# A software pipeline over four steps becomes one over six, with the order of all tasks in a step rewritten

## The chip, the cores and the metric

The kernel runs on one core of one Trainium2 chip. The metric is device time in microseconds (us) of one execution. Five engines matter: TensorE (PE in the rows; PEld is its weight load), VectorE (DVE), ScalarE (ACT), GpSimd (POOL) and SyncE (SP), which here only issues DMAs. Each engine works off its own list of instructions strictly in order; between engines there are only semaphores.

## The reference

The layer is a linear attention with a gated delta rule, followed by a mixture of experts. Cut to what is computed:

```python
x = x + attn(layernorm(x));  x = x + moe(layernorm(x))          # x: 1 x 2048 x 256

def attn(x):                                                     # 16 key heads, 32 value heads, 128 wide
    q, k, v, z = split(x @ W_qkvz.T);  b, a = split(x @ W_ba.T)
    q, k, v = silu(causal_conv4(q, k, v))
    beta, g = sigmoid(b), -exp(A_log) * softplus(a + dt_bias)
    q, k = l2norm(q), l2norm(k)                                  # each key head serves two value heads
    for t in tokens:                                             # state: 128 x 128 for each value head
        state = state * exp(g[t])
        state += outer(k[t], beta[t] * (v[t] - k[t] @ state))
        core[t] = q[t] @ state
    core = rmsnorm(core) * (1 + norm_w) * silu(z)
    return core @ W_out.T

def moe(x):                                                      # 8 experts, best 2, capacity 640
    probs = softmax(x @ Wg);  gates, experts = top2(probs)
    return combine(gates, relu(dispatch(x) @ w1) @ w2)
```

## The kernel before, in words

The program has three parts. Part one normalises x, transposes it into `x_hi` + `x_lo` (two roundings of one fp32 value) and makes the gates. Part two is the attention. Part three does the routing (eight rounds over pairs of token tiles) and the experts.

Part two is cut into 64 iterations: 16 key heads times 4 groups of 512 tokens; a group is 4 chunks (`c`) of 128 tokens, and each key head has two value heads (`r`). The token-by-token recurrence is done chunkwise, so one iteration consists of these tasks:

- projection of q, k and two v (`pe_project` 0 to 3, L460, six matmuls each), copied out by `act_raw`; convolution by `pool_taps` (L535 to L542, the first two taps) and `dve_conv` (L550, the other two); silu by `act_tanh` and `dve_silu` (L564); transposes by `pe_ktrans` (L595), `pe_qtrans` and `pe_vtrans`; norms by ACT's squares and `pool_norms`; products `pe_kk` (L693) and `pe_qk`;
- the decay matrix: `pool_gm` (L587) makes `g_m`, `pe_decay` 0 and 1 (L714) multiplies it, `act_decay` takes the exponential;
- the inverse of a unit triangular 128x128 matrix for each of 8 units, in ten PE stages `pe_inv` 1 to 10, on 32x32 blocks first (L858, L884), then on 64x64 (L888 to L898). Between every two stages DVE or ACT must work on the result: after stage 6 `dve_inv6` (L802, L805), after stage 7 `dve_inv7` (L813), after stage 8 `act_inv8` (L834, L836). Before stage 1 stand `dve_at` (L732), `act_blk` (L820), `dve_inv0` (L767) and a transpose (L771);
- the scan over the chunks: for each, `pe_ks` (L922), `dve_resid` (L940), `pe_tr` (L948), `act_u`, `pe_ktu` (L974), `dve_state` (L990), and beside it `pe_qs` (L931), `act_oq`, `pe_au` (L984), `dve_o` (L999);
- the gate branch `pe_z` (L460), `act_ztanh`, `dve_z`; then `pe_ot` (L1034), `dve_gate`, `pe_out` (L1058) and `dve_acc`.

The tasks of several iterations are interleaved by hand. A step works on up to four iterations at once: `i1` is projected, `i2` is convolved, transposed and inverted, `i3` is scanned and `i4` is gated and put out. `pe_step`, `act_step`, `dve_step`, `pool_step` and `sp_step` are the written lists of tasks of one step, one for each engine, and `steps` writes them out 67 times (three to fill, three to drain). All lists are cut at the same place, so that each of the four stages of an iteration starts and ends within one step. Eight PSUM banks are shared by fixed roles (`bank[0]` for projections, `bank[4]` for the inverse, and so on), so the written order must also keep their users apart.

Outside part two, `rounds` gives round 0 as plain code and the others as a hardware loop.

Of the kernel before, what the change touches and what calls it, by code (L numbers as in the profile page):

```python
# [86 lines left out]
def rounds(eng, n):  # L87

    yield 0
    with eng.Fori(1, n) as i:  # L90
        yield i
# [226 lines left out]
def part2(nc, scope, sem, sb, bank, env):  # L318
# [750 lines left out]
    def sp_step(sp, i1, i2, i3, i4):  # L1069
        if i4:  # L1070
            sp_wout(sp, i4)
        if i1:
            sp_weights(sp, i1)
        if i3:
            sp_zweights(sp, i3)

    def pe_step(pe, i1, i2, i3, i4):
        if i2:
            pe_decay(pe, i2, 0)
            pe_decay(pe, i2, 1)  # L1080
        if i4:
            pe_ot(pe, i4, 0)
        if i2:
            pe_ktrans(pe, i2)
        if i3:
            pe_ks(pe, i3, 0, 0)
            pe_ks(pe, i3, 0, 1)
            pe_qs(pe, i3, 0)
        if i2:
            pe_qtrans(pe, i2)  # L1090
# [3 lines left out]
        if i1:  # L1094
            pe_project(pe, i1, 0)
# [3 lines left out]
        if i2:  # L1099
            pe_vtrans(pe, i2, 0)  # L1100
        if i3:
            pe_ks(pe, i3, 1, 0)
            pe_ks(pe, i3, 1, 1)
        if i4:
            pe_ot(pe, i4, 1)
        if i3:
            pe_tr(pe, i3, 1, 0)
            pe_tr(pe, i3, 1, 1)
        if i2:
            pe_vtrans(pe, i2, 1)  # L1110
            pe_qk(pe, i2)
        if i3:
            pe_au(pe, i3, 0)
        if i2:
            pe_kk(pe, i2)
        if i3:
            pe_ktu(pe, i3, 1, 0)
            pe_qs(pe, i3, 1)
            pe_ktu(pe, i3, 1, 1)
        if i4:  # L1120
            pe_out(pe, i4, 0, i2)
        if i3:
            pe_au(pe, i3, 1)
            pe_ks(pe, i3, 2, 0)
            pe_ks(pe, i3, 2, 1)
        if i1:
            pe_project(pe, i1, 1)
        if i3:
            pe_qs(pe, i3, 2)
            pe_tr(pe, i3, 2, 0)  # L1130
            pe_tr(pe, i3, 2, 1)
# [6 lines left out]
        if i4:  # L1138
            pe_out(pe, i4, 1, i2)
        if i2:  # L1140
            pe_inv(pe, i2, 3)
        if i1:
            pe_project(pe, i1, 3)
        if i2:
            pe_inv(pe, i2, 4)
        if i3:
            pe_ktu(pe, i3, 2, 0)
            pe_au(pe, i3, 2)
            pe_ktu(pe, i3, 2, 1)
        if i2:  # L1150
            pe_inv(pe, i2, 5)
        if i3:
            pe_z(pe, i3, 0, i1)
            pe_ks(pe, i3, 3, 0)
            pe_ks(pe, i3, 3, 1)
        if i2:
            pe_inv(pe, i2, 6)
            pe_inv(pe, i2, 7)
        if i3:
            pe_qs(pe, i3, 3)  # L1160
            pe_tr(pe, i3, 3, 0)
            pe_tr(pe, i3, 3, 1)
        if i2:
            pe_inv(pe, i2, 8)
        if i3:
            pe_ktu(pe, i3, 3, 0)
            pe_ktu(pe, i3, 3, 1)
            pe_au(pe, i3, 3)
        if i2:
            pe_inv(pe, i2, 9)  # L1170
        if i3:
            pe_z(pe, i3, 1, i1)
        if i2:
            pe_inv(pe, i2, 10)

    def act_step(act, i1, i2, i3, i4):
        if i2:
            act_decay(act, i2, 0)
        if i1:
            act_wsplit(act, i1, 0)  # L1180
            act_wsplit(act, i1, 1)
        if i2:
            act_decay(act, i2, 1)
            act_ksquares(act, i2)
        if i3:
            act_u(act, i3, 0, 0)
            act_u(act, i3, 0, 1)
        if i2:
            act_kkeep(act, i2)
            act_qsquares(act, i2)  # L1190
        if i1:
            act_raw(act, i1, 0)
        if i3:
            act_oq(act, i3, 0)
            act_u(act, i3, 1, 0)
            act_u(act, i3, 1, 1)
            act_oq(act, i3, 1)
        if i1:
            act_wsplit(act, i1, 2)
            act_wsplit(act, i1, 3)  # L1200
        if i3:
            act_zsplit(act, i3, 0)
        if i2:
            act_blk(act, i2)
        if i1:
            act_raw(act, i1, 1)
        if i3:
            act_u(act, i3, 2, 0)
        if i2:
            act_pw1(act, i2)  # L1210
        if i3:
            act_oq(act, i3, 2)
            act_zsplit(act, i3, 1)
        if i2:
            act_pw2(act, i2)
        if i1:
# [19 lines left out]
        if i3:
            act_osquares(act, i3, 3)
        if i2:
            act_inv9(act, i2)
        if i1:  # L1240
            act_tanh(act, i1, 2)
        if i3:
            act_ztanh(act, i3, 1)
        if i1:
            act_tanh(act, i1, 3)
        if i2:
            act_inv10(act, i2)

    def dve_step(dve, i1, i2, i3, i4):
# [8 lines left out]
        if i1:
            dve_wsplit(dve, i1, 1)
        if i3:  # L1260
            dve_state(dve, i3, 0, 0)
            dve_state(dve, i3, 0, 1)
            dve_resid(dve, i3, 1, 0)
            dve_resid(dve, i3, 1, 1)
        if i2:
            dve_v(dve, i2, 0)
        if i4:
            dve_gate(dve, i4, 1)
        if i2:
            dve_v(dve, i2, 1)  # L1270
            dve_qkm(dve, i2)
        if i3:
            dve_o(dve, i3, 0)
        if i2:
            dve_at(dve, i2, 0)
            dve_at(dve, i2, 1)
            dve_at(dve, i2, 2)
            dve_at(dve, i2, 3)
        if i3:
            dve_state(dve, i3, 1, 0)  # L1280
            dve_state(dve, i3, 1, 1)
            dve_o(dve, i3, 1)
        if i1:
            dve_wsplit(dve, i1, 2)
        if i3:
            dve_resid(dve, i3, 2, 0)
            dve_zsplit(dve, i3, 0)
            dve_resid(dve, i3, 2, 1)
        if i2:
            dve_inv0(dve, i2)  # L1290
            dve_blk(dve, i2)
            dve_inv1(dve, i2)
        if i1:
            dve_wsplit(dve, i1, 3)
        if i4:
            dve_acc(dve, i4, 0)
        if i2:
            dve_inv2(dve, i2)
        if i1:
            dve_conv(dve, i1, 0, 2)  # L1300
            dve_conv(dve, i1, 0, 3)
        if i2:
            dve_inv3(dve, i2)
        if i1:
            dve_conv(dve, i1, 1, 2)
        if i2:
            dve_inv4(dve, i2)
        if i1:
# [546 lines left out]
```

## Time and profile before

| | us |
|---|---|
| median of 3 runs (3013.09 to 3015.5) | 3013.61 |
| the profiled execution | 3014.06 |
| its span, first to last instruction | 3012.3 |
| PE busy / PEld / DVE / ACT / POOL | 2732.8 / 2238.4 / 2064.4 / 1490.7 / 1708.6 |

Part one takes the first 70 us or so, part two ends near 2552 us, the routing near 2667 us, and the experts with the gathering of their rows take the rest. A busy time says how long instructions stood in an engine; for PE the ends of matmuls are modelled, so neighbours overlap in the rows, and what one task really costs PE is read from the start of one to the start of the next. A bracket behind a row is the idle time of the engine before it and what ended it.

### The profile page before, as it was taken

How to read it: one execution, taken by the hardware profiler on the slowest of the kernel's cores; microseconds unless marked ns; L12 is line 12 of the kernel's file. 1: busy time of each engine (PE TensorE's matmuls, PEld its weight loads, DVE VectorE, ACT ScalarE, POOL GpSimd, SP SyncE). 2: the span in 40 equal slices, each digit the busy share in tenths (PEclk: the TensorE clock that was granted, in tenths of full speed). 3: DMA queues.
4: the chain of work that ended last, by engine and by line, in shares of the span. 5: the costliest groups of instructions: out<-in, count | busy, mean ns of one | idle time of the engine just before them, and what ended most of it. 6: DMA issues, size and time to landing. Idle time of an engine off the chain costs nothing. (4 is left out here: it accounts for less than half of the span.)

```text
span 3012.3 us, 107706 instructions
## 1 busy us (share of the span) xinstructions
PE 2732.8 (91%) x43962; PEld 2238.4 (74%) x43962; DVE 2064.4 (69%) x4693; ACT 1490.7 (49%) x4367; POOL 1708.6 (57%) x2484
## 2 busy tenths in 40 slices
PE   4699999999999999999999999999999998359993
PEld 2488888888888888888888888888878886337772
DVE  3578778787878787888878887888777775401112
ACT  2355555555555555555555555555555553101110
POOL 3666666666666666666666666666666662330004
PEclk9799999999999999999999999999999999579996
DMA  2000000000000000000000000000000000212323
GB/s 105 11 10 6 13 6 13 6 13 6 13 6 13 6 13 6 13 6 13 6 13 6 13 6 13 6 13 6 13 6 13 6 6 9 89 70 93 106 73 92
DMA packets 44108, 70.94 MB, mean 24 GB/s; under 512 B 3952, under 2 KB 32752, under 8 KB 42992
## 3 DMA queue, kind: packets, MB, share of 16 engines
q1 hardware_dynamic: 35312, 50.59, 5.2%
q0 software_dynamic: 3072, 8.39, 0.8%
q8 instruction: 343, 5.62, 0.8%
q10 hardware_dynamic: 5248, 5.24, 0.5%
q14 instruction: 133, 1.09, 0.1%
HBM read 47.44 MB, written 16.78 MB: 21 GB/s over the span
## 5 line engine op out<-in xcount | busy, mean ns | idle before, releaser
L629 POOL TENSOR_SCALAR k_p<-k_ss 128x4 f32<-128x4 f32 x64 | 12.3, 193 | 538.9 <-ACT junk L613 538.9
L490 ACT ACTIVATE raw<-bank 128x512 f32<-128x512 f32 x256 | 152.2, 594 | 232.4 <-PE bank L460 232.4
L1058 PE MATMUL bank<-gated,wo_sb 128*128 128x512 f32 x512 | 248.8, 609 | 0.9 <-issue 0.9
L955 ACT ACTIVATE u_sb<-bank,k_g 128x128 f32<-128x128 f32 x512 | 167.8, 367 | 151.9 <-PE bank L984 139.3
L587 POOL TENSOR_TENSOR g_m<-upto,g_hl 128x1024 fp32r<-128x1024 f32 x128 | 240.6, 1899 | 2.5 <-POOL g_hl L581 0.4
L460 PE MATMUL bank<-x_hi,w_hi 128*128 128x512 f32 x512 | 226.8, 443 | 9.5 <-DVE w_lo L440 7.2
L990 DVE SCALAR_TENSOR_TENSOR state<-state,gate,bank 128x128 f32<-128x128 f32 x512 | 158.7, 340 | 106.6 <-PE bank L974 105.3
L965 ACT ACTIVATE o_q<-bank,q_e 128x128 f32<-128x128 f32 x512 | 159.8, 367 | 142.9 <-PE bank L931 142.9
L940 DVE SCALAR_TENSOR_TENSOR resid<-bank,gate,v_n 128x128 f32<-128x128 f32 x512 | 156.9, 344 | 78.4 <-PE bank L922 43.5
L1814 POOL DMA_INDIRECT y_g<-expert_rows,get_u x32 | 30.5, 954 | 310.1 <-DMA expert_rows<-y_sb 300.6
L460 PE MATMUL bank<-x_hi,w_lo 128*128 128x512 f32 x512 | 202.6, 396 | 0.0
L460 PE MATMUL bank<-x_lo,w_hi 128*128 128x512 f32 x512 | 202.4, 395 | 0.0
L550 DVE SCALAR_TENSOR_TENSOR v_s<-raw,conv_w,v_s 128x512 f32<-128x512 f32 x256 | 195.3, 763 | 4.6 <-POOL v_s L542 2.3
L664 POOL TENSOR_SCALAR k_d<-k_n,gate 128x128 f32<-128x128 f32 x512 | 197.4, 406 | 0.0
L974 PE MATMUL bank<-u_sb,k_d 128*128 128x128 f32 x1024 | 190.1, 288 | 1.7 <-ACT u_sb L955 1.7
L542 POOL TENSOR_TENSOR v_s<-v_s,tap 128x512 f32<-128x512 f32 x128 | 185.6, 1450 | 10.7
L540 POOL TENSOR_SCALAR tap<-raw,conv_w 128x512 f32<-128x512 f32 x256 | 179.2, 700 | 0.0
L550 DVE SCALAR_TENSOR_TENSOR k_s<-raw,conv_w,k_s 128x512 f32<-128x512 f32 x128 | 173.4, 1354 | 1.2 <-POOL k_s L542 1.2
L1011 ACT ACTIVATE junk_o<-o_s 128x256 f32<-128x256 f32 x256 | 106.3, 415 | 128.5 <-DVE o_s L999 121.3
L922 PE MATMUL bank<-state,k_s 128*128 128x128 f32 x1024 | 162.7, 281 | 0.5 <-DVE state L990 0.5
L931 PE MATMUL bank<-state,q_s 128*128 128x128 f32 x1024 | 162.5, 281 | 0.4 <-DVE o_s L999 0.4
L984 PEld LDWEIGHTS bank<-u_sb,attn 128*128 128x128 f32 x1024 | 139.7, 192 | 30.9 <-issue 30.9
(264 smaller groups left out, 8086.2 us busy)
## 6 DMA issues: line engine op xcount, KB each, us to landing
w_sb<-w SPq DMA_DIRECT2D x16, 1024.0 KB, 8.7
w_sb<-w_heads SPq DMA_DIRECT2D x16, 512.0 KB, 4.0
slot_rows<-oacc SPq DMA_DIRECT2D x5, 1024.0 KB, 8.1
d_sb<-slot_rows SPq DMA_DIRECT2D x8, 640.0 KB, 10.7
expert_rows<-y_sb ACTq DMA_DIRECT2D x8, 640.0 KB, 9.1
w_sb<-w_heads SPq DMA_DIRECT2D x16, 256.0 KB, 3.0
wo_sb<-w_out SPq DMA_DIRECT2D x16, 256.0 KB, 2.6
x_all<-x SPq DMA_DIRECT2D x4, 512.0 KB, 5.2
```

The costliest lines, as they stand in the source:

```text
L460: last = pe.matmul(bank[0][:, :], w[:, t, cols], x[:, t, tokens], start=(n == 0), stop=(n == len(terms) - 1))
L540: pool.tensor_scalar(tap1[:, :], raw[:, j, 1:1 + GT], conv_w[:, j, 1:2], 1.0, ALU.mult, ALU.mult).then_inc(s["tap1_done"], 1)
L542: pool.tensor_tensor(conv_out(it, j), conv_out(it, j), tap1[:, :], ALU.add).then_inc(s["taps_done"], 1)
L550: dve.scalar_tensor_tensor(out=conv_out(it, j), in0=raw[:, j, k:k + GT], scalar=conv_w[:, j, k:k + 1], in1=conv_out(it, j), op0=ALU.mult, ...
L587: pool.tensor_tensor(g_m[:, n, :, :], upto[:, :].unsqueeze(1).to_broadcast([P, NU, T]), g_hl[:, n, g_of(it) * NU:(g_of(it) + 1) * NU].unsq ...
L664: last = pool.tensor_scalar(k_d[:, ring(it, 2), c, r, :], k_n[:, c, :], gate2[:, 0, g_of(it) * GC + c, r:r + 1], 1.0, ALU.mult, ALU.mult)
L922: pe.matmul(scan_cols(r, 0), keys(it, c), state[:, r, :], start=True, stop=True).then_inc(s["ks_ready"], 1)
L931: last = pe.matmul(bank[7][:, r * T:(r + 1) * T], q_s[:, ring(it, 4), c * T:(c + 1) * T], state[:, r, :], start=True, stop=True)
L955: act.activation(u_sb[:, r, :], scan_cols(r, 1), ACT.Copy, scale=k_g[:, ring(it, 2), c, r:r + 1]).then_inc(s["u_ready"], 1)
L965: last = act.activation(o_q[:, r, :], bank[7][:, r * T:(r + 1) * T], ACT.Copy, scale=q_e[:, ring(it, 2), c, r:r + 1])
L974: pe.matmul(scan_cols(r, 2), k_d[:, ring(it, 2), c, r, :], u_sb[:, r, :], start=True, stop=True).then_inc(s["ktu_ready"], 1)
L1058: last = pe.matmul(bank[2 + m][:, :], wo_sb[:, r, m * P:(m + 1) * P], gated[:, r, :], start=(r == 0), stop=(r == RV - 1))
```

## The change

The diff changes no task's arithmetic. A step is now called with six iterations, `i1` to `i6`, of which the same iteration is `i2` one step later, and so on; a task that stood late in a step may now stand early in the next one, under the next name. All five lists are written anew in that way, each engine's list being cut at another place. `steps` writes 69 of them. `dve_gate` gains a wait for `dve_z`, which now stands behind it in the list of a step. `rounds` and the loop over pairs of experts on SP become plain Python loops, so no hardware loop is left.

```diff
 def rounds(eng, n):
-    yield 0
-    with eng.Fori(1, n) as i:
-        yield i
+    yield from range(n)
...
+        wait(dve, s["z_done"], it, RV, r + 1)
         wait(dve, s["ot_ready"], it, RV, r + 1)
...
-    def pe_step(pe, i1, i2, i3, i4):
+    def pe_step(pe, i1, i2, i3, i4, i5, i6):
...
+        if i3:
+            pe_inv(pe, i3, 6)
+        if i2:
             pe_decay(pe, i2, 1)
...
+        if i3:
+            pe_inv(pe, i3, 7)
...
-    def pool_step(pool, i1, i2, i3, i4):
+    def pool_step(pool, i1, i2, i3, i4, i5, i6):
+        if i4:
+            pool_attn(pool, i4)
         if i2:
             pool_gsplit(pool, i2)
+        if i6:
+            pool_rr(pool, i6)
+        if i3:
+            pool_taps(pool, i3, 3)
...
     def steps(eng, step):
...
-        for h in range(NK - 1):
-            for k in range(NG, 2 * NG):
-                step(eng, (h, k), (h, k - 1), (h, k - 2), (h, k - 3))
...
+        for n in range(NIT + 5):
+            if n == 3 and step is dve_step:
+                dve.wait_ge(env["slots_zeroed"], 16 * env["NZERO"])
+            step(eng, *((0, n - d) if 0 <= n - d < NIT else None for d in range(6)))
...
-            with sp.Fori(1, NE // 2) as e2:
+            for e2 in range(1, NE // 2):
```

PE, in the middle of part two, from stage 6 of an inverse (`bank<-blk,pt`) to the first matmuls of stage 8 (`left,right`). Here `left,a_t` is stage 7, `state,q_s` is `pe_qs`, `resid,inv_t` is `pe_tr` and `g_m,after_r` is half of `pe_decay`. Before:

```order
L922 MATMUL bank<-state,k_s 128x128 x2
L858 MATMUL bank<-blk,pt 32x32 x32
L884 MATMUL bank<-left,a_t 32x32 x16
L931 MATMUL bank<-state,q_s 128x128 x2
L948 MATMUL bank<-resid,inv_t 128x128 x2
L888 MATMUL bank<-left,right 64x64
L889 MATMUL bank<-right,left 64x64
```

And the same place in the changed kernel:

```order
L920 MATMUL bank<-state,k_s 128x128
L856 MATMUL bank<-blk,pt 32x32 x32
L712 MATMUL bank<-g_m,after_r 128x512 x2
L882 MATMUL bank<-left,a_t 32x32 x16
L946 MATMUL bank<-resid,inv_t 128x128
L929 MATMUL bank<-state,q_s 128x128 x2
L946 MATMUL bank<-resid,inv_t 128x128
L886 MATMUL bank<-left,right 64x64
L887 MATMUL bank<-right,left 64x64
```

Half of the decay product of the following iteration has moved in between stages 6 and 7, which stood side by side.

PE, the next place, from the last matmul of stage 8 to the first two of stage 9 (`pw,a_t` and `right,left`); `u_sb,k_d` is `pe_ktu`, `u_sb,attn` is `pe_au` and `ident,k_s` is `pe_ktrans`. Before:

```order
L889 MATMUL bank<-right,left 64x64
L974 MATMUL bank<-u_sb,k_d 128x128 x2
L984 MATMUL bank<-u_sb,attn 128x128 x2
L893 MATMUL bank<-pw,a_t 64x64
L894 MATMUL bank<-right,left 64x64
```

In the changed kernel:

```order
L887 MATMUL bank<-right,left 64x64
L972 MATMUL bank<-u_sb,k_d 128x128 x2
L593 MATMUL bank<-ident,k_s 128x128 x4
L982 MATMUL bank<-u_sb,attn 128x128 x2
L891 MATMUL bank<-pw,a_t 64x64
L892 MATMUL bank<-right,left 64x64
```

The transposes of k of the following iteration have moved in between stages 8 and 9.

POOL, at the start of part two, around the first `pool_gm` (`g_m<-upto,g_hl`). Before, it stands behind the taps of all four projections, of which the last is seen here:

```order
L535 TENSOR_SCALAR v_s<-raw,conv_w 128x512
L540 TENSOR_SCALAR tap<-raw,conv_w 128x512
L542 TENSOR_TENSOR v_s<-v_s,tap 128x512
L579 CAST g_hl<-gates 128x32
L581 TENSOR_TENSOR g_hl<-gates,g_hl 128x32
L587 TENSOR_TENSOR g_m<-upto,g_hl 128x1024 x2
L572 COPY gate<-gates 128x96
```

In the changed kernel:

```order
L577 CAST g_hl<-gates 128x32
L579 TENSOR_TENSOR g_hl<-gates,g_hl 128x32
L506 COPY conv_w<-conv_all 128x16
L512 MEMSET raw 128x3 x4
L585 TENSOR_TENSOR g_m<-upto,g_hl 128x1024 x2
L533 TENSOR_SCALAR q_s<-raw,conv_w 128x512
L538 TENSOR_SCALAR tap<-raw,conv_w 128x512
L540 TENSOR_TENSOR q_s<-q_s,tap 128x512
```

Both halves of `g_m` now stand in front of the first taps.

## Rows read from the trace of the kernel before

**Rows 1.** Stretches: length, busy PE, PEld, DVE, ACT, POOL; clock, DMA share, GB/s.

```profile
1400.00:1600.00 200.00, 195.51 (x3492) 160.00 (x3494) 159.61 (x360) 115.99 (x344) 132.68 (x196) 1.00 0.03 9
2700.00:2800.00 100.00, 100.00 (x428) 79.36 (x427) 13.86 (x29) 15.84 (x37) 0.00 (x0) 1.00 0.32 103
```

**Rows 2.** Timeline of PE over one step of part two: start, duration, instruction, [idle before].

```profile
1000.58 0.75 PE L858 MATMUL bank<-blk,pt 32*32 32x32 f32 x64
1001.86 0.69 PE L884 MATMUL bank<-left,a_t 32*32 32x32 f32 x32 [0.53 <-DVE left L802]
...
1003.03 0.61 PE L948 MATMUL bank<-resid,inv_t 128*128 128x128 f32 x4
1003.75 0.27 PE L888 MATMUL bank<-left,right 64*64 64x64 f32 x1
...
1005.37 0.61 PE L984 MATMUL bank<-u_sb,attn 128*128 128x128 f32 x4
1006.19 0.27 PE L893 MATMUL bank<-pw,a_t 64*64 64x64 f32 x1 [0.20 <-ACT inv_t L836]
...
1009.94 1.19 PE L714 MATMUL bank<-g_m,after_r 128*128 128x512 f32 x4
1010.97 0.60 PE L1034 MATMUL bank<-ident,o_s 128*128 128x128 f32 x4
1011.52 0.63 PE L595 MATMUL bank<-ident,k_s 128*128 128x128 f32 x4
1011.99 0.61 PE L922 MATMUL bank<-state,k_s 128*128 128x128 f32 x4
...
1019.28 1.06 PE L693 MATMUL bank<-k_s 128*128 128x128 f32 x8
...
1025.07 0.60 PE L931 MATMUL bank<-state,q_s 128*128 128x128 f32 x4
1025.51 0.61 PE L948 MATMUL bank<-resid,inv_t 128*128 128x128 f32 x4
1026.05 0.75 PE L858 MATMUL bank<-blk,blk_t 32*32 32x32 f32 x64
...
1039.64 0.69 PE L884 MATMUL bank<-left,a_t 32*32 32x32 f32 x32 [0.52 <-DVE left L802]
```

**Rows 3.** Waits over the whole span: total us, times, longest.

```profile
PE bank L884 <- DVE left L802: 33.5, 64, 0.5
```

**Rows 4.** Timeline of DVE in the same step as rows 2.

```profile
1001.38 0.43 DVE L802 TENSOR_TENSOR left<-bank,t 128x256 f32<-128x256 f32 x1 [0.24 <-PE bank L858]
...
1024.90 0.45 DVE L771 STREAM_TRANSPOSE blk<-blk_t 128x256 f32<-128x256 f32 x1
```

**Rows 5.** Timeline of PE and DVE in the filling of part two.

```profile
100.99 2.08 PE L714 MATMUL bank<-g_m,after_r 128*128 128x512 f32 x4 [12.48 <-POOL g_m L587]
102.99 1.09 PE L595 MATMUL bank<-ident,k_s 128*128 128x128 f32 x4
...
92.05 2.27 DVE L550 SCALAR_TENSOR_TENSOR v_s<-raw,conv_w,v_s 128x512 f32<-128x512 f32 x2 [1.16 <-POOL v_s L542]
96.81 2.38 DVE L564 SCALAR_TENSOR_TENSOR k_s<-th,k_s 128x512 f32<-128x512 f32 x1
```

**Rows 6.** Timeline of DVE in the routing: its rounds 0, 1 and 2.

```profile
2555.78 0.88 DVE L1671 SCALAR_TENSOR_TENSOR x_tile<-bank,core_r,xin 128x256 f32<-128x256 f32 x2 [3.55 <-POOL core_r L1784]
...
2562.65 0.90 DVE L1671 SCALAR_TENSOR_TENSOR x_tile<-bank,core_r,xin 128x256 f32<-128x256 f32 x2 [0.47 <-PE bank L1594]
...
2569.91 0.88 DVE L1671 SCALAR_TENSOR_TENSOR x_tile<-bank,core_r,xin 128x256 f32<-128x256 f32 x2 [0.57 <-PE bank L1594]
```

**Rows 7.** Timeline of DVE and POOL: convolution tasks with and without the other's work.

```profile
1008.28 0.75 DVE L550 SCALAR_TENSOR_TENSOR v_s<-raw,conv_w,v_s 128x512 f32<-128x512 f32 x1
1033.12 1.73 DVE L550 SCALAR_TENSOR_TENSOR k_s<-raw,conv_w,k_s 128x512 f32<-128x512 f32 x1
...
1033.01 1.29 POOL L542 TENSOR_TENSOR v_s<-v_s,tap 128x512 f32<-128x512 f32 x1
```

More of the change, by code:

```diff
@@ L1122, in pe_step @@
         if i3:
-            pe_au(pe, i3, 1)
             pe_ks(pe, i3, 2, 0)
             pe_ks(pe, i3, 2, 1)
[L1126 to L1131, printed above, removed]
+            pe_au(pe, i3, 1)
         if i2:
@@ L1137, in pe_step @@
             pe_inv(pe, i2, 2)
-        if i4:
-            pe_out(pe, i4, 1, i2)
+        if i1:
+            pe_project(pe, i1, 3)
+        if i3:
+            pe_tr(pe, i3, 2, 0)
+            pe_tr(pe, i3, 2, 1)
+            pe_qs(pe, i3, 2)
         if i2:
             pe_inv(pe, i2, 3)
[L1142 to L1145, printed above, removed]
         if i3:
             pe_ktu(pe, i3, 2, 0)
-            pe_au(pe, i3, 2)
-            pe_ktu(pe, i3, 2, 1)
@@ L1156, in pe_step @@
         if i2:
[L1157 to L1158 removed]
+            act_raw(act, i2, 1)
         if i3:
[L1160 to L1162 removed]
+            act_pw1(act, i3)
         if i2:
[L1164 removed]
+            act_raw(act, i2, 2)
+        if i1:
+            act_wsplit(act, i1, 1)
         if i3:
[L1166 to L1168 removed]
+            act_pw2(act, i3)
@@ L1201, in act_step @@
-        if i3:
-            act_zsplit(act, i3, 0)
+            dve_silu(dve, i3, 3)
+        if i2:
+            dve_wsplit(dve, i2, 3)
+        if i4:
+            dve_state(dve, i4, 0, 0)
+            dve_state(dve, i4, 0, 1)
+        if i3:
+            dve_v(dve, i3, 0)
+        if i4:
+            dve_resid(dve, i4, 1, 0)
+            dve_resid(dve, i4, 1, 1)
+        if i5:
+            dve_gate(dve, i5, 1)
+        if i3:
+            dve_v(dve, i3, 1)
+        if i4:
+            dve_o(dve, i4, 0)
@@ L1203, in act_step @@
+        if i3:
+            dve_qkm(dve, i3)
+            dve_at(dve, i3, 0)
+            dve_at(dve, i3, 1)
+            dve_at(dve, i3, 2)
+            dve_at(dve, i3, 3)
+        if i4:
+            dve_state(dve, i4, 1, 0)
         if i2:
-            act_blk(act, i2)
-        if i1:
-            act_raw(act, i1, 1)
+            dve_conv(dve, i2, 0, 2)
+        if i4:
+            dve_state(dve, i4, 1, 1)
         if i3:
-            act_u(act, i3, 2, 0)
+            dve_inv0(dve, i3)
+            dve_blk(dve, i3)
+            dve_inv1(dve, i3)
@@ L1236, in act_step @@
[L1236 to L1249, printed above, removed]
+            dve_inv3(dve, i3)
         if i1:
             dve_wsplit(dve, i1, 0)
+        if i4:
+            dve_state(dve, i4, 2, 0)
+        if i5:
+            dve_acc(dve, i5, 1)
@@ new lines, in dve_step @@
+        if i3:
+            dve_inv4(dve, i3)
+        if i2:
+            dve_silu(dve, i2, 0)
+        if i4:
+            dve_state(dve, i4, 2, 1)
+            dve_o(dve, i4, 2)
+        if i3:
+            dve_inv5(dve, i3)
+        if i2:
+            dve_conv(dve, i2, 2, 2)
+        if i4:
+            dve_resid(dve, i4, 3, 0)
+            dve_resid(dve, i4, 3, 1)
+        if i3:
+            dve_inv6(dve, i3)
+            dve_inv7(dve, i3)
+        if i2:
+            dve_conv(dve, i2, 2, 3)
+            dve_silu(dve, i2, 1)
@@ L1252, in dve_step @@
+        if i4:
+            dve_zsplit(dve, i4, 1)
+        if i2:
+            dve_conv(dve, i2, 3, 2)
+        if i4:
+            dve_z(dve, i4, 0)
+        if i2:
+            dve_conv(dve, i2, 3, 3)
+        if i4:
+            dve_state(dve, i4, 3, 0)
+        if i1:
+            dve_wsplit(dve, i1, 1)
+            dve_wsplit(dve, i1, 2)
+        if i4:
+            dve_o(dve, i4, 3)
+            dve_state(dve, i4, 3, 1)
         if i3:
             dve_start(dve, i3)
-            dve_resid(dve, i3, 0, 0)
@@ L1255, in dve_step @@
-            dve_resid(dve, i3, 0, 1)
+        if i2:
+            dve_silu(dve, i2, 2)
         if i4:
             dve_gate(dve, i4, 0)
[L1258 to L1266, printed above, removed]
-        if i4:
[L1268 to L1308, printed above, removed]
-            dve_conv(dve, i1, 1, 3)
-        if i3:
-            dve_o(dve, i3, 2)
-        if i2:
-            dve_inv5(dve, i2)
```

260 lines of the change are left out of this document (131 added, 129 removed).

## The prediction, made before the changed kernel had run

> **What bounds the kernel now.** I read the stretches first. In part two PE is busy for 195.5 of 200 us, DVE for 159.6, POOL for 132.7, ACT for 116.0, and the granted clock is 1.00, that is 2.4 GHz; in the experts PE is busy for 100 of 100 [rows 1]. So a new order can win in part two only what PE waits there. The timeline of one step shows the step: stage 7 of the inverse starts at 1001.86 and again at 1039.64, 37.78 us apart [rows 2]. The list of waits says that stage 7 waits for DVE in every one of the 64 steps, 33.5 us in all, 0.52 each [rows 3]. The short waits are hidden in the rows, since ends on PE are modelled; I find them from start to start. A group of four 128x128 matmuls costs 0.44 (1025.07 to 1025.51) in front of its like and 0.54 (1025.51 to 1026.05) in front of a stage of the inverse [rows 2]. By that measure three more places wait: 1003.03 to 1003.75 is 0.72, so 0.18 in front of stage 8; 1005.37 to 1006.19 is 0.82, so 0.28 in front of stage 9; 1010.97 to 1011.52 is 0.55, so 0.11 in front of the transposes of k [rows 2]. Together 0.53 + 0.18 + 0.28 + 0.11 = 1.10 us per step.
>
> **The change, part by part.** No task is added, and the matmuls of a step are the same. What counts is what stands under each chain that goes from PE to another engine and back.
>
> Stages 6 to 8. From the start of stage 6 (1000.58) to that of stage 8 (1003.75) are 3.17 us [rows 2]. This chain is DVE's: `left`, the transposes, and the sign change stand on it one after another, DVE came to it idle (0.24 before `left`) [rows 4], and the changed list of DVE has the same instructions in the same order. So it stays 3.17. PE waits for 0.53 + 0.18 = 0.71 of it. Into it moves half of the decay product, 1.03 / 2 = 0.515 (1009.94 to 1010.97) [rows 2], which no longer costs anything elsewhere. Gain 0.515, and about 0.1 is still waited for, in front of stage 8.
>
> That half splits two stages on 32x32 blocks which stood together, so PE changes once more into small blocks and back. The rows price a change into them at 0.54 - 0.44 = 0.10 [rows 2]; I take as much for the way back. These 0.10 + 0.10 fit into the 0.71 - 0.515 = 0.195 that is left of the wait, so they cost nothing as long as the chain of 3.17 decides. The Trainium skill (TensorEngine Tiling (Array Packing), Key Properties) says that changing the tiling mode drains TensorE, which speaks against this edit. If the two changes came on top of the chain, 62 x 0.2 = 12 us of the gain below would go, and the sum would be 2973 instead of 2961.
>
> Stages 8 to 9. The chain through ACT is 2.44 long (1003.75 to 1006.19), with 0.28 waited [rows 2]. The transposes of k, 0.47 (1011.52 to 1011.99) [rows 2], move in: more than the wait, so the wait goes. Gain 0.28. What is late next there: these transposes need the silu of k. On DVE one convolution (0.75 [rows 7]) and that silu (as long, by the same row) stand behind the sign change that releases stage 8: 1.5 us, against 1.62 of PE for stage 8 and `pe_ktu` (1003.75 to 1005.37) [rows 2]. So they are covered by 0.1; the queue behind a late one is the rest of PE's step.
>
> The wait in front of the transposes, 0.11, goes with the move, since they no longer follow the decay product at once. Gain 0.11.
>
> A new wait. Stage 1 needs kk, then DVE's eight `dve_at`, ACT's copy, DVE's mask and transpose. In rows that is 1019.28 to 1024.90 + 0.45 = 1025.35, so 6.07 [rows 2, 4]. PE fills it today with 1026.05 - 1019.28 = 6.77 [rows 2]. In the new order `pe_qs` and `pe_tr` of chunk 2 (1025.07 to 1026.05, 0.98, of which 0.10 is the change of blocks and stays) go behind the inverse's third stage. What is left is 6.77 - 0.88 = 5.89, so stage 1 waits 0.18, with the time of a semaphore 0.20. Loss 0.20. Bounds: 0, if DVE is early with `dve_at`; 0.6, if DVE comes late from `dve_o` and `dve_qkm`, which stand right ahead.
>
> Other waits I laid out place by place and found covered by 0.1 us or more: `pe_qk` and `pe_kk` behind `dve_v`, the scan's pairs, bank 0 between `dve_z` and the next projection. They are close to nothing on either side, and I take zero, with 0.3 each way as bounds for all of them. The new wait in `dve_gate` is for DVE's own earlier work and costs nothing; queued behind it is `dve_z`, which stands in front of it by a step or has its own wait.
>
> Sum of a step: 0.515 + 0.28 + 0.11 - 0.20 = 0.70. Of the 64 steps [rows 3] I leave the first and the last to the ends: 62 x 0.70 = 43.7 us.
>
> The filling. PE waits 12.48 us for `g_m`, which POOL makes behind all taps, and transposes k at 102.99 [rows 5]. With `g_m` ahead of the taps, the transposes need only the silu of k, and DVE has the first v convolved at 92.05 + 2.27 = 94.3 [rows 5]. The silu of k, which took 2.38 beside `g_m` [rows 5], should take about 0.75 without it (a convolution of the same shape: 0.75 [rows 7]), so k is transposed at about 95.1, 8 us earlier. The convolutions of the next iteration and one more round of POOL now stand in front of the first inverse, so I take 6 of the 8; bounds 0 and 8. The drain is the same chain of inverse, scan and output for the last iteration, cut elsewhere: 0, bounds 8 either way.
>
> The loops. In the routing the first, written-out round lasts 2562.65 - 2555.78 = 6.87, the first looped one 2569.91 - 2562.65 = 7.26 [rows 6]. The 0.39 I put down to the loop, seven times: 2.7. For the seven rounds in part one I take a third of that, 1; bounds 0 and 2.7. The experts win nothing, as PE is full there [rows 1].
>
> Sum: 43.7 + 6 + 2.7 + 1 = 53.4 of the profiled execution's 3014.06, which gives 2960.7. The median is 0.45 less than the profiled execution; I say 2961.
>
> **Rivals.**
>
> *The waits only move.* PE's 1.10 us per step come back elsewhere, since three engines run in strict order and the new lists touch every handover. For it: most of the covers above are a tenth or two of a microsecond. Against it: the two chains that are waited for are the only ones that go to and fro without other work between. If nothing is left in the steps and half in the filling, 3014 - 3 - 4 = 3007; with a longer drain 3012.
>
> *DVE becomes the bound, through POOL.* A DVE instruction that reads two operands from SBUF is stretched while POOL adds: a convolution takes 0.75 alone and 1.73 when it starts just behind a POOL addition of 1.29 [rows 7]. In the new lists the silu of q and a convolution stand ahead of `dve_inv5` and `left`, at about the time when POOL does the taps of the last v of the step. Ahead of `left` DVE had 0.24 in hand [rows 4]; the new list has one `dve_acc` and one `dve_state` less between stages 4 and 6, which I estimate at 0.9 in all, to about 1.1 in hand. One stretch of 1.0 is covered by that. A second one, which is the point from which it decides, brings 0.9 into each step, or, when both meet POOL's full 1.29 and the taps of the next v follow, up to 1.5. The gain turns into 1.5 - 0.70 = 0.8 lost: 62 x 0.8 - 9.7 = 40 us slower, 3054. The Trainium skill (SBUF — State Buffer, on the shared port pair) has the sharper form of it: whichever of the two starts first holds the ports for its whole instruction and the other blocks fully. The 1.73 against 1.29 + 0.75 less the 0.11 between the starts agrees nearly with that.
>
> *All of it goes.* The 1.10 and some tenths in the scan vanish, no new wait comes: 62 x 1.1 + 12 = 80, so 2934.
>
> That the change does not do what it says is excluded: the rows of the order show the moves.
>
> **How the numbers follow.** The forecast (2940 to 2985) gets 0.62, the moved waits 0.18, POOL and DVE 0.10, all gone 0.10. A measurement of this kernel can tell about 0.2%, 6 us. Faster by more: 0.62 + 0.10 + half of 0.18 = 0.81; within: the other half, 0.09; slower: 0.10. The range goes from 2932 to 3010, which leaves out the third case and a little of the second.
>
> **What would show it.** Right: no idle time in front of stage 7, a step of 37.1 us from stage 7 to stage 7, about 0.1 in front of stage 8 and none in front of stage 9; the first transposes of k near 95 and the first stage 7 some 6 us earlier; rounds of the routing at 6.9. Wrong: a PE wait on `blk` (stage 1) above 0.6, idle time in front of stage 6 or of the transposes of k, or DVE's convolutions and silus well over 0.75 in the mean. The prediction fails if the step stays above 37.7.

## The result, and the profile after

The changed kernel takes 2991.86 us in the median of 4 runs (2990.88 to 2993.55), the kernel before 3013.64 beside it: a ratio of 0.9927 with a 95% interval of 0.991 to 0.9944. It is faster by 21.8 us, 0.7%; 53 had been forecast. The profiled spans, 3012.3 and 2991.8 us, differ by 20.5 at the same mean clock (0.965). All numbers below are read against those spans. In part two the line numbers of the changed kernel are two lower than before (stage 7 is L882 instead of L884).

The stretch in part two, to be read beside the first of [rows 1]: columns as there.

```profile
1400.00:1600.00 200.00, 198.40 (x3629) 163.88 (x3629) 163.18 (x358) 118.97 (x345) 136.71 (x190) 1.00 0.03 9
```

PE is busy for 198.4 us of 200 where it was busy for 195.5; in the experts (2700 to 2800) it is busy for 100 of 100 as before. By this view alone the waits are gone. But the busy share on PE counts modelled ends, and the gain per step is small: the timeline of PE over one step, to be read beside [rows 2], goes from stage 7 to stage 7 in 37.50 us (1217.50 to 1255.00), against 37.78 (the median of the 63 intervals is 37.53 against 37.80).

```profile
1216.15 0.75 PE L856 MATMUL bank<-blk,pt 32*32 32x32 f32 x64
1216.83 0.73 PE L712 MATMUL bank<-g_m,after_r 128*128 128x512 f32 x2
1217.50 0.69 PE L882 MATMUL bank<-left,a_t 32*32 32x32 f32 x32
...
1219.32 0.27 PE L886 MATMUL bank<-left,right 64*64 64x64 f32 x1
...
1220.94 0.60 PE L593 MATMUL bank<-ident,k_s 128*128 128x128 f32 x4
1221.38 0.61 PE L982 MATMUL bank<-u_sb,attn 128*128 128x128 f32 x4
...
1221.92 0.27 PE L891 MATMUL bank<-pw,a_t 64*64 64x64 f32 x1
...
1228.49 0.60 PE L946 MATMUL bank<-resid,inv_t 128*128 128x128 f32 x4
1228.93 0.60 PE L600 MATMUL bank<-ident,q_s 128*128 128x128 f32 x4
1229.47 0.72 PE L972 MATMUL bank<-u_sb,k_d 128*128 128x128 f32 x4
1230.03 0.60 PE L674 MATMUL bank<-ident,v_s 128*128 128x128 f32 x4
...
1230.90 0.61 PE L920 MATMUL bank<-state,k_s 128*128 128x128 f32 x4
1231.50 1.13 PE L699 MATMUL bank<-q_s,k_s 128*128 128x128 f32 x8
1232.46 0.60 PE L674 MATMUL bank<-ident,v_s 128*128 128x128 f32 x4
...
1233.57 0.39 PE L946 MATMUL bank<-resid,inv_t 128*128 128x128 f32 x2
1233.85 1.16 PE L691 MATMUL bank<-k_s 128*128 128x128 f32 x8
1234.84 0.39 PE L972 MATMUL bank<-u_sb,k_d 128*128 128x128 f32 x2
...
1239.29 0.61 PE L982 MATMUL bank<-u_sb,attn 128*128 128x128 f32 x4
1240.01 0.68 PE L856 MATMUL bank<-blk,blk_t 32*32 32x32 f32 x58
...
1255.00 0.69 PE L882 MATMUL bank<-left,a_t 32*32 32x32 f32 x32
```

From here on k.state is `pe_ks`, q.state `pe_qs`, k_d.u `pe_ktu`, q.k and k.k `pe_qk` and `pe_kk`, tr `pe_tr`; u is the copy that ScalarE makes of tr's result. A number behind one of them is the chunk, and a second one the value head.

The reader is to see, from start to start: stage 6 to stage 8 is 3.17 us as before, with the half of the decay product in it; no row carries an idle time in brackets; but k_d.u after the q transposes starts after 0.54 (1228.93 to 1229.47) and takes 0.56, where a group of four costs 0.44; q.k starts 0.60 after k.state (1230.90 to 1231.50) and takes 0.96, where its eight need 0.89; k.k starts 0.28 after the two matmuls of tr (1233.57 to 1233.85), where two cost 0.22, and takes 0.99; and stage 1 starts 0.72 after `pe_au` (1239.29 to 1240.01), 0.18 more than the 0.54 of [rows 2]. The waits have changed their places.

Stage 7 for the first and the last time, on PE, in the kernel before and in the changed one:

```profile
129.04 0.83 PE L884 MATMUL bank<-left,a_t 32*32 32x32 f32 x32 [0.54 <-DVE left L802]
2514.88 0.69 PE L884 MATMUL bank<-left,a_t 32*32 32x32 f32 x32 [0.53 <-DVE left L802]
```

```profile
123.30 0.89 PE L882 MATMUL bank<-left,a_t 32*32 32x32 f32 x32
2495.57 0.69 PE L882 MATMUL bank<-left,a_t 32*32 32x32 f32 x32 [0.52 <-DVE left L800]
```

They split the 20.5 us: 5.7 are won up to the first stage 7, 13.5 in the 63 intervals between (2385.8 to 2372.3; 2.2 of it in the first and the last of them), and 1.2 behind the last. Forecast were 43.7 for the steps. The prediction named a step of 37.1 as the sign that it is right and one above 37.7 as the sign that it fails; the 37.50 lies between. In the routing a round now lasts 6.82 us (DVE L1671 starts at 2536.84, 2543.66 and 2550.48), against 7.26 of [rows 6] and 6.9 forecast.

Theory A, after this reading: the two edits do what was forecast, and most of their gain is taken back by three handovers (k.state(1) to q.k 0.225 us, tr(1,1) to k.k 0.155, the q transposes to k_d.u 0.20) that the new order left with less work under them. The rivals: another chain sets the step whatever the order (B), or the rest is lost to stops of PE that no semaphore explains (C).

### The profile page after: what moved, and what is told of

Read it like the earlier page. It is cut to its first block and busy times, and to the rows that moved or that the text cites. A ratio compares the mean times of both kernels' runs of the same rounds, so it can differ in the third digit from the quotient of the medians.

```text
span 2991.8 us, 106875 instructions
## 1 busy us (share of the span) xinstructions
PE 2762.6 (92%) x43962; PEld 2263.2 (76%) x43962; DVE 2090.2 (70%) x4693; ACT 1514.9 (51%) x4367; POOL 1796.8 (60%) x2484
## 5 line engine op out<-in xcount | busy, mean ns | idle before, releaser
L988 DVE SCALAR_TENSOR_TENSOR state<-state,gate,bank 128x128 f32<-128x128 f32 x512 | 168.0, 338 | 146.7 <-PE bank L972 145.3
L1057 PE MATMUL bank<-gated,wo_sb 128*128 128x512 f32 x512 | 242.2, 596 | 0.9 <-issue 0.9
L662 POOL TENSOR_SCALAR k_d<-k_n,gate 128x128 f32<-128x128 f32 x512 | 216.3, 445 | 0.2 <-issue 0.2
L720 ACT ACTIVATE decay<-bank 128x512 f32<-128x512 f32 x128 | 76.5, 597 | 261.7 <-PE bank L712 254.0
L972 PE MATMUL bank<-u_sb,k_d 128*128 128x128 f32 x1024 | 197.2, 294 | 1.3 <-ACT u_sb L953 1.3
L972 PEld LDWEIGHTS bank<-u_sb,k_d 128*128 128x128 f32 x1024 | 151.2, 189 | 51.6 <-issue 31.7
L538 POOL TENSOR_SCALAR tap<-raw,conv_w 128x512 f32<-128x512 f32 x256 | 190.0, 742 | 0.0
L946 PE MATMUL bank<-resid,inv_t 128*128 128x128 f32 x1024 | 183.5, 281 | 0.4 <-DVE resid L938 0.2
L920 PEld LDWEIGHTS bank<-state,k_s 128*128 128x128 f32 x1024 | 149.7, 191 | 37.8 <-DVE state L988 16.6
L533 POOL TENSOR_SCALAR k_s<-raw,conv_w 128x512 f32<-128x512 f32 x64 | 44.4, 693 | 219.1 <-ACT raw L488 219.1
```

Of the source, the lines that this page charges most:

```text
L538: pool.tensor_scalar(tap1[:, :], raw[:, j, 1:1 + GT], conv_w[:, j, 1:2], 1.0, ALU.mult, ALU.mult).then_inc(s["tap1_done"], 1)
L662: last = pool.tensor_scalar(k_d[:, ring(it, 2), c, r, :], k_n[:, c, :], gate2[:, 0, g_of(it) * GC + c, r:r + 1], 1.0, ALU.mult, ALU.mult)
L920: pe.matmul(scan_cols(r, 0), keys(it, c), state[:, r, :], start=True, stop=True).then_inc(s["ks_ready"], 1)
L946: pe.matmul(scan_cols(r, 1), inv_t[:, ring(it, 2), c * RV + r, :], resid[:, r, :], start=True, stop=True).then_inc(s["tr_ready"], 1)
L972: pe.matmul(scan_cols(r, 2), k_d[:, ring(it, 2), c, r, :], u_sb[:, r, :], start=True, stop=True).then_inc(s["ktu_ready"], 1)
L988: dve.scalar_tensor_tensor(out=state[:, r, :], in0=state[:, r, :], scalar=gate3[:, 2, g_of(it) * GC + c, r:r + 1], in1=scan_cols(r, 2), op ...
```

## The experiments

All times are medians beside runs of the kernel before on the same chip. "Floor" is the shortest distance between two stages 7 of a run, leaving out the last interval of each run (in qs_between the first), a shorter one of 33.8 to 36.8 us, in which a step is not full. It is 37.76 us for the kernel before and 37.49 for the changed one.

**v_first.** In the changed kernel the second half of v is transposed behind q.k; before, it was ahead of it. This run puts it back.

```diff
+            pe_vtrans(pe, i2, 1)
             pe_qk(pe, i2)
-            pe_vtrans(pe, i2, 1)
```

> The changed kernel with one edit: TensorE transposes the second half of v (L674) before it takes q by k (L699), not after. Theory A (the missing gain sits in the three handovers that I took as covered: k.state(1) to q.k 0.225 us, tr(1,1) to k.k 0.155, q transposes to k_d.u 0.20, together 0.58 per step): q.k then finds v of half 0 ready at 1231.35 and k.k finds half 1 ready before tr(1,1) ends, so both waits go: 0.38 x 62 steps = 23.6 us, 2968 us (2962 to 2975), floor of the step 37.12. Theory B (something else, VectorE's or ScalarE's order, sets the step, and waits only change places): 2992 (2988 to 2996), with 0.3 or more of new wait before stage 1 (L856) or before k_d.u. Theory C (the missing gain is lost to TensorE's stops without a semaphore in the 32x32 groups): the waits go but the mean step falls by less than half, 2980 or more.

Measured: 2966.67 us (2965.79 to 2968.86), 25 us less than the changed kernel, floor 37.12. PE at the same place:

```profile
1220.55 0.61 PE L920 MATMUL bank<-state,k_s 128*128 128x128 f32 x4
1220.99 0.60 PE L674 MATMUL bank<-ident,v_s 128*128 128x128 f32 x4
1221.43 1.06 PE L699 MATMUL bank<-q_s,k_s 128*128 128x128 f32 x8
1222.33 0.39 PE L946 MATMUL bank<-resid,inv_t 128*128 128x128 f32 x2
```

k.state to v is 0.44, v to q.k 0.44, q.k takes 0.90. Both waits are gone and none has come in their place. So A holds against B, and the releaser is shown: in the changed kernel DVE makes the two halves of `v_n` at these times, and q.k (1231.50) and k.k (1233.85) start 0.15 and 0.06 after their ends. In the kernel `pe_qk` waits for the first half of `v_n` and `pe_kk` for the second.

```profile
1230.66 0.69 DVE L681 TENSOR_TENSOR v_n<-bank,k_f 128x512 f32<-128x512 f32 x1
1233.10 0.69 DVE L681 TENSOR_TENSOR v_n<-bank,k_f 128x512 f32<-128x512 f32 x1 [0.51 <-PE bank L674]
```

**decay_back and ktrans_back.** Each undoes one of the two edits on which the sum was built.

```diff
             pe_decay(pe, i2, 0)
+            pe_decay(pe, i2, 1)
...
-            pe_decay(pe, i2, 1)
             pe_inv(pe, i3, 7)
```

```diff
-            pe_ktrans(pe, i2)
             pe_au(pe, i4, 3)
             pe_inv(pe, i3, 9)
+            pe_ktrans(pe, i2)
```

> The changed kernel with the second half of decay put back beside the first on TensorE (ahead of stage 5), so that nothing stands between stages 6 and 7 again. Theory A (moving it took away about 0.5 us of wait per step, and 0.58 of other waits gave most of it back): stage 7 (L884) waits for L802 again for about 0.5 us, 0.515 x 62 = +32 us, 3024 us (3015 to 3030). Rival (what little the change gained came from elsewhere, and the wait before stage 7 was hidden by something that waits anyway): 2992 to 3000.

> The changed kernel with the k transposes (L593) put behind stage 9 instead of ahead of it, so that stage 9 has only au(3) and the two k_d.u to cover ScalarE's copy of stage 8's result. Theory A: stage 9 waits again, +0.28 x 62 = +17 us, 3009 us (3003 to 3014). Rival (the k transposes only filled time that another wait takes up later): 2992 (2988 to 2997).

Measured: 3020.53 us without the first (+28.7, that is 0.46 a step) and 3009.16 without the second (+17.3, 0.28 a step). The lists of waits show what came back; columns as in [rows 3], and the first row is the very row of before. Of decay_back:

```profile
PE bank L882 <- DVE left L800: 33.5, 64, 0.5
```

Of ktrans_back:

```profile
PE bank L891 <- ACT inv_t L834: 14.3, 64, 1.3
```

Both edits are worth about what the prediction said, 0.46 for 0.515 and 0.28 for 0.28 (by the floors, 37.96 and 37.73, it is 0.47 and 0.24). The missing gain was not theirs.

**loops_only.** The kernel before with the loops written out and nothing else.

```diff
-    yield 0
-    with eng.Fori(1, n) as i:
-        yield i
+    yield from range(n)
...
-            with sp.Fori(1, NE // 2) as e2:
+            for e2 in range(1, NE // 2):
```

> The kernel before with nothing changed but the loops: the rounds of parts one and three and SyncE's loop over expert pairs are written out. Forecast from rows: 2.7 us in the routing rounds and 1 us in part one less, 3010 us (3008 to 3013). Rival (written-out code costs as much in instruction transfers as the loop's branch did): 3013.6, no difference. Of the 20.5 us by which the profiled spans differ, 1.7 lie behind the last stage 7, so a gain of more than 4 us here would mean that the loops also changed part two.

Measured: 3006.58 us, a ratio of 0.9981 (0.9972 to 0.999), so 6.1 us less with an interval of about 3 to 8.5. The size is nearer to 6 than to the 3.7 forecast, though the interval holds both, and the time lies below the 3008 to 3013 that was expected. Its profiled span is 8.1 us shorter, and says where: 3.9 us ahead of the first stage 7, 2.1 behind the last (the changed kernel wins 1.2 there, not the 1.7 of the expectation), and 2.2 in the steps between, where the order is the old one; 1.4 of these are stops of PE that this execution doesn't have (see pe_shifted). The last products of part one, on PE, in the kernel before and in this run:

```profile
55.02 1.97 PE L304 MATMUL bank<-wba_sb,xt_tile 128*128 128x64 f32 x8
```

```profile
51.61 1.97 PE L302 MATMUL bank<-wba_sb,xt_tile 128*128 128x64 f32 x8
```

Part one is 3.4 us shorter, where I had taken 1 by analogy with the routing. It follows that of the 5.7 us won up to the first stage 7 only 125.16 - 123.30 = 1.9 belong to the new order of the filling. The transposes of k start at 94.01 there and at 99.45 in this run, so the new order brings them 5.4 forward, where 8 was forecast; that they come near the forecast 95 is the loops' doing. From there to the first stage 7 it takes 29.3 us, and 25.7 in this run: 3.6 are lost again, where the prediction took off 2.

**zeros_last.** A part of what the filling missed led to DVE. In the changed kernel POOL starts `g_m` at 70.26, ahead of the convolutions, and it lasts until 74.0. DVE in that stretch:

```profile
70.55 0.48 DVE L1418 MEMSET right<- 128x512 f32 x1
71.07 1.13 DVE L1420 SCALAR_TENSOR_TENSOR m<-junk,m 128x32 f32<-128x32 f32 x1
72.12 2.03 DVE L1423 COPY right<-id 32x256 f32<-32x256 f32 x1
74.17 0.28 DVE L1425 COPY left<-id 32x256 f32<-32x256 f32 x1
```

One copy takes 0.28 us and its twin 2.03. The run is v_first with DVE's zeroing of `inv_t` put behind these copies, so that they come ahead of `g_m`.

```diff
-            dve.memset(inv_t[:, :, :, :], 0.0)
...
+            dve.memset(inv_t[:, :, :, :], 0.0)
             dve.memset(pw1[:, :, :, :], 0.0).then_inc(s["zeroed"], 1)
```

> The run v_first with VectorE's zeroing of inv_t (1.76 us) moved to the end of its preparation, so that its four copies into left and right (0.28 us each when nothing holds them) lie before POOL's first g_m, not beside it. Theory P (in the changed kernel POOL's g_m, moved ahead of the convolution, held VectorE's copies: one took 2.03 us and ended with g_m, and w_lo and the first projection came 1.8 us later than with the loops alone): the copies take 0.3 us again, the first projection starts near 74.5 instead of 76.3 us, the whole is 1.5 to 2 us shorter, 2965. Rival (the copies were slow for another reason, such as the fetch of instructions at the start of the block): they stay at 1 to 2 us wherever they stand.

Measured: 2965.19 us in a single run, which by itself can't be told from the 2965.79 to 2968.86 of v_first; the rows decide. DVE:

```profile
69.62 0.25 DVE L1419 SCALAR_TENSOR_TENSOR m<-junk,m 128x32 f32<-128x32 f32 x1
69.79 0.27 DVE L1422 COPY right<-id 32x256 f32<-32x256 f32 x1
...
71.55 1.76 DVE L1426 MEMSET inv_t<- 128x2048 f32 x1 [0.47 <-issue]
...
73.89 1.07 DVE L438 TENSOR_TENSOR w_lo<-w_sb,w_hi 128x256 fp32r<-128x256 f32 x1
```

The copies are short where `g_m` doesn't run, the zeroing is as long beside it as without it, and the next instruction with two operands in SBUF is held instead: `w_lo`, 1.07 where it takes 0.42 alone. The first projection starts at 75.1 instead of 76.3 (74.5 was forecast), and the first stage 7 is 1.2 us earlier than in v_first. So 1.2 of the missing 4 us of the filling come from this hold. Moving `g_m` forward had a price on DVE that I hadn't counted. The Trainium skill (SBUF — State Buffer, Who interferes with whom) says that a DVE instruction in a two-port mode, or one with two SBUF inputs beside a GpSimd one that reads SBUF, and that GpSimd instruction exclude each other for their whole length. These rows agree: copy and `w_lo` end 0.14 and 0.28 us after `g_m` does (74.01 in the changed kernel, 74.68 here), and a MEMSET, which reads nothing, is not touched. That the copy, which has one operand, runs in such a mode is not shown by a row.

**tr_early, kk_early, q_early.** Three steps at what is left in v_first: the 0.20 ahead of k_d.u and the 0.18 ahead of stage 1. They follow the line numbers of the kernel before, since a helper adds two lines. The first puts tr(0,0) and tr(0,1) ahead of the last two matmuls of projection 0. The second puts k.k ahead of tr(1,1). The third puts the pair behind the second matmul of the projection, the q transposes behind the fourth, and takes over zeros_last. The first part of the diff below is in the form that it has there.

```diff
-            pe_project(pe, i1, 0)
-            pe_tr(pe, i3, 0, 0)
-            pe_tr(pe, i3, 0, 1)
-            pe_qtrans(pe, i2)
+            pe_project(pe, i1, 0, {2: first_tr, 4: q_trans})
...
-            pe_tr(pe, i3, 1, 1)
             pe_kk(pe, i2)
+            pe_tr(pe, i3, 1, 1)
             pe_ktu(pe, i3, 1, 0)
```

> The run v_first (2966.7 us) with the two products tr(0,0) and tr(0,1) (L946) issued ahead of the last two matmuls of projection 0, not behind them, so that some 0.47 us more of TensorE's own work lies between tr and the k_d.u that waits for ScalarE's u. Theory A: the 0.20 us before and inside k_d.u of chunk 0 goes and nothing takes its place: 0.20 x 62 = 12.4, 2954 us (2949 to 2960), floor of the step 36.93. Rival (tr now waits for ScalarE's copy L843 that ends some 0.1 us before it, or the time reappears before k.state(1)): 2964 to 2970, with a wait before L946 or L920.

> The run tr_early with one more edit: k.k (L691) goes ahead of tr(1,1), so that the chain from k.k over VectorE's a_t, ScalarE's blk_t and VectorE's two steps to stage 1 of the inversion starts 0.22 us earlier. Theory A (the 0.18 us that is left before stage 1, 0.385 instead of 0.205, is this chain's): about 0.15 x 62 = 9 us less than tr_early, 2945 us (2940 to 2952). Rival (VectorE's qk_m stands ahead of a_t and ends no earlier, or k_d.u(1,1) now waits for u): no less than tr_early, 2954 or more, with a new wait before L972.

> The run kk_early (2953.4 us, floor of the step 36.96) with two edits: the pair tr(0,0), tr(0,1) goes behind the second matmul of projection 0 and the q transposes (L600 of the changed kernel) behind its fourth, so that ScalarE's squares of q end earlier; and VectorE's zeroing of inv_t stands last as in the run zeros_last. Theory A (tr_early only moved the wait: the transposes of v half 1 now wait 0.145 + 0.03 us for ScalarE's squares of q, which wait for the q transposes): that wait goes too, 0.17 x 62 = 10.5, and 1.2 in the filling, 2942 us (2937 to 2948), floor 36.79. Rival (tr now waits for ScalarE's copy L843 of the inversion, or k_d.u for u): floor 36.9 or more, 2949 to 2953.

Measured, in this order: 2963.28 us (floor 37.06), 2953.38 (36.96), 2945.34 (36.79). The first was a miss, 3 us gained for 12 (5 by the two ratios to the kernel before, 0.9848 and 0.9831). Why, PE and ACT of tr_early show:

```profile
1217.69 0.28 ACT L622 ACTIVATE junk<-bank 128x128 f32<-128x128 f32 x1 [0.45 <-PE bank L602]
...
1218.81 0.61 PE L922 MATMUL bank<-state,k_s 128*128 128x128 f32 x4
...
1219.07 0.19 ACT L622 ACTIVATION_READ_ACCUMULATOR junk<-bank 128x1 f32 x1
1219.40 0.63 PE L676 MATMUL bank<-ident,v_s 128*128 128x128 f32 x4
```

k.state to v has become 0.59 (1218.81 to 1219.40), since v half 1 waits for ACT's last square of q (the kernel's `pe_vtrans` waits for it, and it ends at 1219.26), and ACT had sat idle until the q transposes came. The 0.20 was gone, and 0.17 of it had turned into a wait 1.5 us later, which v_first had hidden under the first. Once the q transposes also come earlier (q_early), PE shows 0.44 there again:

```profile
1207.37 0.61 PE L922 MATMUL bank<-state,k_s 128*128 128x128 f32 x4
1207.81 0.60 PE L676 MATMUL bank<-ident,v_s 128*128 128x128 f32 x4
```

kk_early brought 9.9 us for 9 forecast, though its 2953.38 lies outside the expected 2940 to 2952, which counted on all of tr_early's 12: `pe_au` to stage 1 is 0.54 there (1223.64 to 1224.18), as it was in [rows 2], so the new wait ahead of stage 1 was the chain of k.k that the prediction named. q_early, at a ratio of 0.9777 (0.9763 to 0.979) to the kernel before, beats both kernels, and its floor is the forecast 36.79; its time lies inside the 2937 to 2948 expected.

**pe_shifted and qs_between.** Theory C had a true core. In the changed kernel the mean interval is 0.16 us above the floor (0.11 before): in 12 steps PE stops inside stage 2 for more than 0.3 us without a semaphore. (Counted are the steps between 300 and 2450 us.) One such stop on PE:

```profile
1053.49 0.74 PE L856 MATMUL bank<-pw,pt 32*32 32x64 f32 x34
1054.80 0.64 PE L856 MATMUL bank<-pw,pt 32*32 32x64 f32 x30 [0.57 <-issue]
```

I counted PE's recorded instructions (weight loads, matmuls, semaphore instructions) from the start. All 12 stops lie at number 193 or 194 modulo 256 (14018, 19393, 28865 and so on), in v_first's 11 again at these, and in the kernel before, whose loops' instructions come on top, its 3 stops lie at 129. On the instruction queue the changed kernel has 301 packets between 300 and 2450 us, and PE 301.5 times 256 instructions in that time. Theory F: a block of 256 instructions arrives late. The two runs shift PE's stream by waits that are already met (31 of the 64 are left in the trace), and put 8 slower instructions between projection 2 and stage 2 of q_early.

```diff
+            for _ in range(64):
                 pe.wait_ge(s["zeroed"], 2)
```

```diff
             pe_project(pe, i1, 2)
+            pe_qs(pe, i3, 2)
             pe_inv(pe, i2, 2)
...
-            pe_qs(pe, i3, 2)
```

> The changed kernel with 64 more instructions in TensorE's stream at the start of part two (waits that are already met), nothing else. Theory F (TensorE's stops in stage 2, which all lie at the same instruction number modulo 256, are its instruction blocks arriving late): about as many stops, each again at one number modulo 256 of the stream, but in other steps, at the places of the program that stand 64 instructions earlier. Rival (they belong to certain steps, such as a queue of other transfers or a head's first step): the stops stay in the same steps and move modulo 256 by 64. The time in either case 2992 (2987 to 2997).

> The run q_early with q.state(2) (8 instructions, 0.45 us) put between projection 2 and stage 2 of the inversion, not behind tr(2). Theory F (a block of 256 instructions is asked for some 2.1 us before the dense stage 2 reaches its border and needs 2.5 us): 0.45 us more between them lets the block arrive, the 8 to 12 stops inside stage 2 go, and the mean step comes down to within 0.05 of its floor (0.10 to 0.15 above it in the runs so far), about 4 us; a wait before stage 3 of up to 0.2 us per step may take that back, which the floor would show apart. Rival (the stops have another cause, such as other transfers on their queue): as many stops as in q_early.

Measured: pe_shifted takes 2995.56 us in a single run (its first projection starts at 80.00 instead of 76.30), with 8 stops, again at 193 or 194 and not 31 further; four lie at the border of the same block as before the shift, four at others. So it is the border of a block and not a place in the program. The place of the border within stage 2 counts too. In the changed kernel number 193 falls into stage 2 in 28 of these steps: where it falls on one of the first 57 of its 128 instructions PE never stops, and where it falls later PE stops in 12 of 14. qs_between has 2 stops where q_early has 6, though the border falls into stage 2 as often (27 and 28 times), and its mean is 0.06 above its floor instead of 0.11 (no stops and 0.05 were forecast; it is one execution of each). All of this speaks for F; why stage 2 of the old order, with 30 borders in it, has only 2 stops (the third is in stage 6) stays open. But qs_between takes 2951.63 us, 6 more than q_early, since the floor rose by 0.19: q.state(2) waits there for DVE's `o` (it ends at 1183.53, PE starts at 1183.68). The stops cost some 7 us in the changed kernel (the sum of the 12), and I have no order that saves them for nothing.

## Why the prediction missed

The direction was right, the time inside the range, and the gain two and a half times too large. The steps won 13.5 us where 43.7 were forecast. By the prediction's parts:

- *Stages 6 to 8, 0.515.* Held. The chain stayed 3.17 (1216.15 to 1219.32), no idle time stands ahead of stage 7, and taking the move back costs 0.46 a step. That the two changes of block size cost nothing held with it: the half of the decay product takes 0.67 between the two stages (1216.83 to 1217.50), 0.155 more than the 0.515 that was counted for it, but inside a chain that is waited for anyway. By the rule of the Trainium skill (TensorEngine Tiling (Array Packing), Key Properties) such a change drains TensorE; the 0.155 agrees with that.
- *Stages 8 to 9, 0.28, and the transposes of k, 0.11.* Held. The first stands in ktrans_back with 0.28.
- *The new wait ahead of stage 1, 0.20.* Held: 0.18, and kk_early takes it away.
- *"Other waits ... found covered by 0.1 us or more ... I take zero, with 0.3 each way."* This step failed. The three handovers (`pe_qk` and `pe_kk` behind `dve_v`, and a pair of the scan) cost 0.20 + 0.225 + 0.155 = 0.58 a step, outside the bound and twice as much as the 0.28 that the step won. v_first gives back 0.37 of it by one edit, and tr_early with q_early the rest. In the kernel before, v half 1 stood ahead of q.k, and a whole projection between tr(0,1) and k_d.u; PE at these places:

```profile
1013.32 0.61 PE L948 MATMUL bank<-resid,inv_t 128*128 128x128 f32 x4
1015.16 0.61 PE L974 MATMUL bank<-u_sb,k_d 128*128 128x128 f32 x4
...
1016.04 0.69 PE L922 MATMUL bank<-state,k_s 128*128 128x128 f32 x4
1016.57 0.60 PE L1034 MATMUL bank<-ident,o_s 128*128 128x128 f32 x4
1017.01 0.66 PE L948 MATMUL bank<-resid,inv_t 128*128 128x128 f32 x4
1017.50 0.60 PE L676 MATMUL bank<-ident,v_s 128*128 128x128 f32 x4
1017.94 1.06 PE L701 MATMUL bank<-q_s,k_s 128*128 128x128 f32 x8
```

From tr to k_d.u were 1.84 us there; 0.98 are left. I had compared sums of busy times with lengths of chains and so set a margin of a tenth, but each handover adds 0.06 to 0.15 between the producer's end and PE's start. A cover counted as 0.1 was none: in the changed kernel the first half of `v_n` ends at 1231.35, and PE would have come to q.k at 1230.90 + 0.44 = 1231.34. Small gains that I left out come to about 0.13: before, k.state(1) took 0.53 from start to start (1016.04 to 1016.57) and tr 0.49 (1017.01 to 1017.50), where a group costs 0.44. So 0.70 - 0.58 + 0.13 = 0.25, beside a floor that fell by 0.27.

- *The filling, 6, and the loops, 3.7.* Together not far off (6.9 of 9.7), by luck, and wrong apart: the loops brought 6, the new filling 1.9. Of the 4 that the filling missed, some 2.5 lie ahead of the transposes of k: 1.2 went to DVE's copies held by `g_m`, and the silu of k, put at 0.75 once `g_m` was out of its way, took 1.75 (92.21 to 93.96). The other 1.6 lie behind them, where 3.6 were lost and not 2; no run takes these apart.
- *Stops at block borders* were in no part of the sum. They took some 6 us more than before (7.3 us in 12 stops, against 1.4 in 3).
- *The rivals.* The waits that only move, given 0.18, describe the result better than the forecast did: most of the wait moved. POOL and DVE did not become the bound, though the sign named for them, convolutions well over 0.75 in the mean, is there in both kernels. On DVE, by form, before and after:

```profile
L550 DVE SCALAR_TENSOR_TENSOR k_s<-raw,conv_w,k_s 128x512 f32<-128x512 f32 x128 | 173.4, 1354 | 1.2 <-POOL k_s L542 1.2
L548 DVE SCALAR_TENSOR_TENSOR k_s<-raw,conv_w,k_s 128x512 f32<-128x512 f32 x128 | 151.5, 1183 | 3.5 <-POOL k_s L540 1.2
```

The convolutions of k take 1354 and 1183 ns in the mean where one alone takes 0.75 us [rows 7], but DVE had time for it: the chain of stages 6 to 8, which is DVE's, kept its 3.17.

## What to carry to other kernels

Where three engines run in strict order, price every handover that the new order touches, not only those that wait today: from the producer's end to the consumer's start, with the 0.06 to 0.15 us that were seen between the two here, against the work that now stands between. A margin below a tenth was a wait here, and three of them ate 0.58 of a gain of 0.70 us per step. Then undo the parts one by one: two neighbours swapped, which look harmless, were worth 25 us here, more than the 21.8 that the whole change had won.

## What the runs showed of the hardware

A dense stretch of small matmuls can outrun PE's instruction transfers. Stage 2 issues 128 instructions in some 0.9 us, and in all 12 stops of the changed kernel the packet on the instruction queue had begun 1.4 to 2.0 us ahead of the stop, the packet before it 16 to 19 us earlier, and PE went on 1.3 to 1.6 us after the packet's end. The Trainium skill (Runtime: NRT & Kernel Launch, Instruction fetch mechanics) says that instructions come in blocks of 256 and that crossing a border is mostly hidden, because an engine issues more slowly than its blocks are filled. The blocks agree with the 256 of these traces, and so does "mostly": 12 of some 301 borders stop PE here. The reason given doesn't hold inside stage 2, whose 32x32 matmuls and weight loads issue at 7 ns each: in its second half 12 of 14 borders cost a stop of 0.3 to 1.1 us.

Written-out code was faster than looped code here, by about 0.4 us for each round of routing (7.26 to 6.82) and 3.4 us for the seven looped rounds of part one (55.02 to 51.61).

The hold between DVE and POOL acts on one instruction and not on the next: beside the same `g_m` a MEMSET of 0.48 us took 0.48, and a copy of 0.28 took 2.03.
